# First routing of a two-layer modulated transformer: order of sums, modulation and gate rows, and layout of the one-hot blocks

## What was changed

In the first routing the counts come first. After them TensorE makes 6 of the 12 column blocks of the second modulation, then the token sums, then the other 6 blocks. The gate rows of the second layer are no longer made in the routing: TensorE makes the first two pairs after the first two quarters of the first expert group and the last two after its third quarter, in PSUM banks 4 and 5, ScalarE copies them in that group, and GpSimd's nine small operations on the modulation follow its first four gathers. In both routings A1 has the token tile (r, of 8) as its outermost axis, so that the block a product streams is contiguous, and VectorE and ScalarE write it with a stride.

```diff
-        PARTS = ((0, 0, 4), (0, 4, 12), (1, 0, 12))
+        PARTS = ((0, 0, 4), (0, 4, 12), (1, 0, 6), (1, 6, 12))
...
-                self.A1 = over.ring(3, 2, NS, 8, dt=f16)
+                self.A1 = over.ring(3, 8, 2, NS, dt=f16)
...
             def gate_pair(p):
                 pe.wait_ge(s["modg"], 17)
-                if p == 3:
-                    pe.wait_ge(s["gb"], 1)
+                if p >= 2:
+                    pe.wait_ge(s["gb"], p - 1)
                 for b in (2 * p, 2 * p + 1):
-                    m = gate(1, 0, ps[5 + p % 3][:, 256 * (b % 2):], b)
+                    m = gate(1, 0, ps[4 + p % 2][:, 256 * (b % 2):], b)
...
             def routing(l):
...
                 if l == 0:
-                    for p in range(4):
-                        gate_pair(p)
+                    mod_columns(2)
...
-                            m = mm(m_.mp, m_.S1[n % 3][:, :, r], m_.A1[n % 3][:, :, :, r], n == 0 and r == 0,
+                            m = mm(m_.mp, m_.S1[n % 3][:, :, r], m_.A1[n % 3][:, r], n == 0 and r == 0,
                                    n == 4 * m_.CH - 1 and r == 7)
                         m.then_inc(s["mp_ps"], 1)
+                if l == 0:
+                    mod_columns(3)
...
                     up(j, 0)
                     up(j, 1)
+                    if j == 0:
+                        gate_pair(0)
+                        gate_pair(1)
+                    if j == 1:
+                        pe.wait_ge(s["gb"], 4)
...
                     up(j, 2)
+                    if j == 0:
+                        gate_pair(2)
+                        gate_pair(3)
                     up(j, 3)
...
             pe.wait_ge(s["hT"], NT)
-            mod_columns(2)
             routing(0)
-            pe.wait_ge(s["gb"], 4)
             first_experts()
...
-                    tt(a1[:, 0], hot, bc(m_.tok[:, ch, g:g + 8], 1, NS), ALU.mult).then_inc(s["rt"], 1)
+                    tt(a1[:, :, 0].rearrange("p r j -> p j r"), hot, bc(m_.tok[:, ch, g:g + 8], 1, NS), ALU.mult).then_inc(s["rt"], 1)
...
                     e.activation(m_.PR, m_.PR, ACT.Exp).then_inc(s["rt_a"], 1)
-
-                    act.wait_ge(s["modc_ps"], 3)
-                    copy(modT[:, 1, :, :], pc).then_inc(s["modc"], 1)
-                    for p in range(4):
-                        act.wait_ge(s["gb_ps"], p + 1)
-                        copy(GB1[:, 2 * p:2 * p + 2, :].rearrange(FLAT), ps[5 + p % 3][:, :]).then_inc(s["gb"], 1)
...
-                    e.activation(m_.A1[u % 3][:, 1], m_.A0[u % 2], ACT.Copy, scale=pcol[:, 0:1]).then_inc(s["a1_a"], 1)
+                    e.activation(m_.A1[u % 3][:, :, 1].rearrange("p r j -> p j r"), m_.A0[u % 2], ACT.Copy, scale=pcol[:, 0:1]).then_inc(s["a1_a"], 1)
+                if l == 0:
+                    act.wait_ge(s["modc_ps"], 4)
+                    copy(modT[:, 1, :, :], pc).then_inc(s["modc"], 1)
...
                     up(u)
+                    if u in (1, 2):
+                        for p in (2 * u - 2, 2 * u - 1):
+                            act.wait_ge(s["gb_ps"], p + 1)
+                            copy(GB1[:, 2 * p:2 * p + 2, :].rearrange(FLAT), ps[4 + p % 2][:, :]).then_inc(s["gb"], 1)
...
                 iota(m_.slot_no, [[128, NS]], m_.CH * NT * 128, 1).then_inc(s["rt_p"], 1)
-                if l == 0:
-                    for step in range(9):
-                        gates(1, step)
...
                 for t in range(4):
                     fetch(0, t)
+                for step in range(9):
+                    gates(1, step)
```

More of the change, by code:

```diff
@@ L709, in mod_columns @@
                 pe.wait_ge(s["cT"], 1)
-                pe.wait_ge(ld_mw[part], 16)
+                pe.wait_ge(ld_mw[min(part, 2)], 16)
                 if part:
-                    pe.wait_ge(s["modc"], part + 1)
+                    pe.wait_ge(s["modc"], min(part + 1, 3))
                 w = (WM0, WM1)[l]
```

## The computation

```python
mod = (silu(c) @ wmod).reshape(8, 6, 1, -1)
sa, ca, ga, sb, cb, gb = (mod[:, i] for i in range(6))
ga = (2 * (ga >= 0) - 1) * jnp.maximum(jnp.abs(ga), 0.25)     # gb the same
x = x + ga * attention(layernorm(x) * (1 + ca) + sa)
h = layernorm(x) * (1 + cb) + sb
x = x + gb * experts(h)
# layer 0: 4 experts, softmax router, the best 2, normalised; silu(h w1) * (h w3) @ w2
# layer 1: 8 experts, sigmoid router, the best one; gelu(h W1) @ W2
```

## The kernel as it stood

| | |
|---|---|
| median of 3 runs | 1877.55 us (1870.69 to 1877.89) |
| profiled execution, its own time | 1875.63 us |
| its span | 1873.9 us |
| mean granted TensorE clock | 0.916 of full |
| busy: TensorE, weight loads | 1600.0 us (85%), 1181.0 us (63%) |
| busy: VectorE, ScalarE, GpSimd | 1178.0, 884.3, 1107.8 us |
| share of TensorE in the chain that ended last | 58% |

### Profiler output for the unedited kernel

The page is one execution under the profiler, slowest core; times in us unless marked ns, Lnnn a source line. Parts: engine busy times, 40 slices in busy tenths (PEclk is TensorE's granted clock), DMA queues, the critical chain, the costliest instruction groups (busy, mean ns, idle before and its releaser), DMA issues.

```text
span 1873.9 us, 37950 instructions
## 1 busy us (share of the span) xinstructions
PE 1600.0 (85%) x13740; PEld 1181.0 (63%) x13740; DVE 1178.0 (63%) x1810; ACT 884.3 (47%) x1928; POOL 1107.8 (59%) x949
## 2 busy tenths in 40 slices
PE   6699999977899999999999558788887856799992
PEld 5455555556688888888888433334433335789882
DVE  7789998975333333333444486999999996322224
ACT  6544444434344444444544266444443335455553
POOL 5577787633333333333444399999997985455543
PEclk9899999985799999999999866999998886899996
DMA  5013233118333323333443320011012233566665
GB/s 204 23 45 113 98 105 113 46 49 311 96 100 99 91 93 96 102 103 102 142 136 91 124 90 1 6 27 31 25 28 74 73 124 113 191 228 226 229 219 188
DMA packets 118333, 204.13 MB, mean 109 GB/s; under 512 B 28480, under 2 KB 78672, under 8 KB 113040
## 3 DMA queue, kind: packets, MB, share of 16 engines
q1 hardware_dynamic: 102080, 132.22, 21.9%
q0 software_dynamic: 16080, 69.48, 10.7%
HBM read 138.09 MB, written 63.57 MB: 108 GB/s over the span
## 4 chain that ended last, share of the span: by engine, by line
PE 58%; POOL 12%; DVE 12%; issue 6%; DMA 6%; ACT 3%; SPq 0%; POOLq 0%; DVEq 0%; ACTq 0%
PE ps L697 55%; POOL BIG L2142 10%; DVE BIG L1223 6%; DMA BIG<-HB,BIG 3%; DVE BIG L1694 1%; ACT BIG L1745 1%; DMA BIG<-YT 1%; DVE X L1223 1%; DMA HB<-BIG 1%; PE ps L939 1%; POOL BIG L2338 1%; PE ps L811 1%; POOL X L2142 1%; DVE bnst L1230 1%; PE ps L999 1%
## 5 line engine op out<-in xcount | busy, mean ns | idle before, releaser
L697 PE MATMUL ps<-BIG 128*128 128x256 f16 (+9 forms) x11272 | 1286.3, 288 | 128.0 <-DVE BIG L1672 43.6
L697 PEld LDWEIGHTS ps<-BIG 128*128 128x128 f16 (+3 forms) x11272 | 967.4, 101 | 412.1 <-issue 75.9
L2142 POOL TENSOR_TENSOR BIG<-BIG 128x512 f16<-128x512 f32 (+6 forms) x547 | 770.0, 1441 | 430.1 <-ACT BIG L1745 412.7
L1745 ACT ACTIVATE BIG<-BIG 128x512 f16<-128x512 f32 (+3 forms) x543 | 333.6, 626 | 298.7 <-DVE BIG L1223 266.2
L1223 DVE TENSOR_TENSOR BIG<-BIG 128x512 f16<-128x512 f32 (+9 forms) x334 | 267.4, 808 | 286.5 <-ACT BIG L1745 281.0
L1745 ACT ACTIVATE BIG<-ps 128x64 f32<-128x64 f32 (+7 forms) x799 | 280.9, 411 | 334.8 <-PE ps L697 220.2
L1223 DVE TENSOR_TENSOR BIG<-ps,BIG 128x512 f32<-128x512 f32 (+4 forms) x481 | 327.3, 741 | 42.4 <-PE ps L697 40.5
L1223 DVE TENSOR_TENSOR BIG<-BIG,ps 128x512 f32<-128x512 f32 (+2 forms) x212 | 125.1, 594 | 263.1 <-PE ps L697 247.3
L2280 POOL DMA_INDIRECT YT<-BIG x109 | 108.8, 998 | 199.3 <-ACT BIG L1745 198.7
L1694 DVE TENSOR_REDUCE BIG<-BIG 128x160 f32<-128x2560 f32 x64 | 182.5, 2851 | 0.0
L2274 POOL DMA_INDIRECT BIG<-HB,BIG x109 | 108.8, 998 | 57.7 <-DVE BIG L1223 26.5
(11 more groups left out here) (133 smaller groups left out, 916.1 us busy)
## 6 DMA issues: line engine op xcount, KB each, us to landing
WD<-BIG SPq DMA_DIRECT2D x80, 256.0 KB, 2.5
BIG<-in_v SPq DMA_DIRECT2D x32, 512.0 KB, 4.4
BIG<-in_w SPq DMA_DIRECT2D x24, 512.0 KB, 4.0
BIG<-WD SPq DMA_DIRECT2D x32, 384.0 KB, 7.3
BIG<-YT SPq DMA_DIRECT2D x24, 512.0 KB, 4.8
HB<-BIG SPq DMA_DIRECT2D x64, 128.0 KB, 1.8
WG<-BIG SPq DMA_DIRECT2D x32, 256.0 KB, 3.2
BIG<-WD SPq DMA_DIRECT2D x16, 512.0 KB, 5.2
```

The source lines that it names most:

```text
L697: return e.matmul(o, lhsT, rhs, start=start, stop=stop, skip_group_check=True)
L1745: return e.activation(o, i, ACT.Copy)
L2142: return e.tensor_tensor(o, a, b, op)
```

## Measured

The kernel now needs 0.59% more time.

| | before | after |
|---|---|---|
| median | 1875.01 us, 11 runs (1867.73 to 1879.2) | 1886.47 us, 11 runs (1879.32 to 1889.21) |
| ratio after to before | | 1.0059 (1.0041 to 1.0076), 11 us slower |
| profiled execution, its own time; span | 1875.63; 1873.9 us | 1890.11; 1888.4 us |
| mean granted clock of TensorE | 0.916 | 0.917 |
| busy: TensorE, VectorE, ScalarE, GpSimd | 1600.0, 1178.0, 884.3, 1107.8 us | 1585.4, 1198.0, 904.2, 1108.7 us |

The counts alone tell where to look: TensorE is 14.6 us less busy, but VectorE 20.0 and ScalarE 19.9 us more, with the same number of instructions on each of the two (1810 and 1928).

What follows compares the result with a forecast made beforehand. With nothing overlapping the first routing, its chain was taken to set the end one for one. Gains of 9.1 and about 0.3 us, less gate rows (2 to 3.3) and up to 1 us waiting, gave minus 6.5: 1871 us, range 1865 to 1877.

Steps and rivals of the forecast that it cites:

- the pace of VectorE: First routing's token sums: VectorE paces a unit at 1.41 us, about 1.65 if the write is slower; eight end at 463.7.
- forecast gain of 9.1 us in the first routing: After the first routing's sums: the tail starts at 465.9 instead of 475.0, so 9.1 us gained.
- The second routing: Second routing, already paced by VectorE: the change gives about 0.3 us there.
- The other side: Both routings' strided writes well over 2.5 us a unit, gate rows and copies 4 us in experts: 1880 us; slower 0.07.
- The counts were to come earlier: First routing: with counts before the modulation, VectorE's scan starts near 445.9 instead of 450.46, 4.6 us earlier.
- slot numbers: First routing, after the scan: slot numbers are ready at 450.5 instead of 455.1.
- Half the second layer's modulation: First routing, TensorE: half the modulation, 5.2 us, fits in the time until slot numbers are ready.
- The other half: After the first routing's sums: the modulation's remaining half lies in the wait for the gather.
- The contiguous block: Token sums on TensorE: without the strided block a 140-column product takes 140 to 150 ns instead of 257.
- The gate rows cost TensorE: Gate rows moved into the first experts: 3.3 us given back at the measured rate, perhaps 2 at full clock.
- 2 to 4.3 were forecast: First experts: gate rows give back 3.3 us, perhaps 2, plus up to 1 us where ScalarE waits for them.

## Looking back

### Why the prediction was wrong

**The main cause.** The sums run in units of eight token tiles: VectorE and ScalarE write a one-hot block, A1, and TensorE streams it in eight products. A1 was laid out for its reader, and its writers kept their old walk: within each group of eight, a 2-byte element now lands 280 bytes from the one before (2 times 70 elements of 2 bytes). VectorE's product into it takes 2558 ns where it took 442 before, and ScalarE's copy 2768 for 758. VectorE now sets the pace of a unit at 3.36 us: with ScalarE's copy alone cut to 1327 ns, the stretch from the router's bias to the reading of the first sums stayed at 39.77 us, against 39.78 in the changed kernel and 35.05 in the kernel before. With the new layout put alone into the kernel before, the time was 1885.99 us, ratio 1.0060 (1.0037 to 1.0083), as large as the measured loss of 1.0059. With the new layout and order kept and A1 written in runs of 70 neighbours, the kernel took 1870.26 us, 0.9961 (0.9947 to 0.9975) of the kernel before. The Trainium skill, page "Vector Engine (DVE) Microarchitecture Reference", section "5.2 Measured stream behaviour on trn2", says that a port keeps its full rate only while its elements come in runs of at least two adjacent 4-byte words, and that a destination which steps 24 words at every element takes 2.50 ns for each, measured with 4-byte elements; by that figure the product is estimated at 1.4 us. The trace agrees in direction and not in size: 2558 ns for 560 elements of 2 bytes are 4.57 ns each, and the measurement decides.

**The step that failed** is the pace of VectorE. The prediction put a unit at 1.41 us as before, and at "about 1.65" with a slower write. It measured 3.36. Eight units times the missing 1.71 us are 13.7 us: the sums were to be read at 465.9 and were read at 479.49, 13.6 us later. A forecast gain of 9.1 us in the first routing thus became a loss of 4.7 in that stretch. The estimate of 1.65 had no row under it: none of the rows given with it shows an operation that writes with such a step. A price taken from operations that write neighbours was carried over to one that doesn't.

**The second routing** was forecast to gain about 0.3 us. It lost 3.7 (16.95 us from the scan to the sums read, against 13.28), for the same reason: its four units were paced by VectorE already, and its operations on 312 elements went from a mean of 317 to 940 ns. The prediction saw that pace and still gave the slower write no cost there.

**The other side** was named: strided writes that slow both engines to well over 2.5 us a unit, gate rows and copies that cost 4 us in the experts, and 1880 us. The writes were the mechanism; the gate rows did not cost 4 us. The time was low: by the prediction's own sum, 1880 us with those 4 us leaves about 2.6 us for a unit, where 3.36 was measured, and the second routing's 3.7 us were left out. Its chance of 0.07 was too small for a term that nothing had measured.

**The steps that held.** The counts were to come earlier: VectorE's scan, which follows them, was to begin near 445.9 and began at 445.54; slot numbers were to be ready at 450.5 and VectorE began the units at 450.13. Half the second layer's modulation took 5.21 us and fitted beside that work. The other half ended at 483.43, in the wait for the gather. The contiguous block made a product 1.15 / 8 = 144 ns, in place of 257, with the granted clock at 0.50 (1.2 GHz) in both kernels; 140 to 150 was forecast. But TensorE was then no longer what the sums waited for: of the 7.2 us that it saved on them, none showed. The gate rows cost TensorE 1.06 and 1.05 us in the first expert group, about the 2 us forecast at full clock. The first experts took 572.3 to 573.4 us in the four kernels with the new order and 570.2 and 571.6 in the two with the old one, 2.0 us less in the mean; 2 to 4.3 were forecast.

**What the order and the layout are worth.** With A1 as before and only the order changed, the kernel took 1872.78 us, 0.9982 (0.9965 to 0.9999) of the kernel before, with 6.6 us less up to the first sums and 1.8 more in the first experts. The order was a gain of a few microseconds, barely clear of noise, under a loss of a dozen. The layout was forecast to add to it. Even written in its own order it did not: 27.95 us up to the first sums against 28.41 with the order alone, and 13.86 against 13.27 at the second. That this kernel, at 1870.26 us, lies within 1 us of the 1871 forecast for the change is in part luck: VectorE took 1.91 us a unit in it, not 1.65, and the second sums were read 0.6 us later than in the kernel before, not 0.3 earlier.

### What to carry to other kernels

A layout has a writer and a reader, and each axis that is made contiguous for one becomes a stride for the other, unless the walk of the writer is turned too. Price both sides; where the trace has no operation with the new step, treat the price as unknown and give that a real chance. Here turning the table and the intermediate block as well took the whole loss away, 1870.26 us where the same layout written across took 1886.47, but gave no gain that is clear of noise over the old layout with the new order, 1872.78 us. Once the reader waits for the writer, a faster reader is worth nothing: look at the idle time before its instructions first.

### What the runs showed of the hardware

Not expected were the sizes. All are for 128 partitions and float16 in SBUF; the rows of ScalarE and VectorE are for 560 elements.

| operation | step of the write | step of the read | ns |
|---|---|---|---|
| ScalarE copy | neighbours | neighbours | 762 |
| ScalarE copy | neighbours | 16 bytes | 1327 |
| ScalarE copy | 280 bytes | neighbours | 2768 |
| VectorE product, the kernel before | neighbours | neighbours | 442 |
| VectorE comparison and product, mean | neighbours, or runs of 70 | neighbours; one operand repeated along the innermost axis | 733 |
| VectorE product | 280 bytes | neighbours | 2558 |
| TensorE product, 140 columns at clock 0.50 | | neighbours | 144 |
| TensorE product, 140 columns at clock 0.50 | | 16 bytes | 257 |

On ScalarE the write with a step of 280 bytes cost 2006 ns more than neighbours, the read with a step of 16 bytes 565. The two differ in the step as well as in the direction, and no run has a write with 16 bytes or a read with 280, so how much belongs to the direction is not shown. By the step of its blocks TensorE too pays for reading 16 bytes apart, 113 ns for 140 columns. In the second routing, with 312 elements and a step of 2 times 39 times 2 = 156 bytes, ScalarE's copy went from 556 to 1618 ns. Shorter steps of the write were not run, so where the price begins is open. That ScalarE's strided write slows VectorE's is excluded as the cause here: VectorE's mean stayed at 1619 ns when ScalarE's write was made contiguous (1615 with both strided). The other direction was not tested: in every run with a stepped copy on ScalarE, VectorE wrote with its stride beside it. The Trainium skill, page "Advanced Engine Details and Errata", section "SBUF Cachelines", gives lines of 16 bytes and a penalty for accesses that each go to another line. The reads with a step of 16 bytes agree with it: 1327 against 762 ns on ScalarE, 257 against 144 on TensorE.
